# The residual moved into the output matmul of three attentions, with a new order around it

## The chip, the cores and the metric

The kernel runs on one Trainium2 chip, on its 8 cores at once. Each core has five engines with a queue of their own: TensorE (PE in the profile), VectorE (DVE), ScalarE (ACT), GpSimd (POOL) and SyncE (SP), which issues transfers here. Each core computes one of the 8 elements of the batch and no core waits for another. The metric is the device time of the slowest core in microseconds, less is better.

## The reference

One token block x of 112 x 256 per core passes through four residual steps; a context of 375 x 256 is read by the first and the third. All is float32.

```python
x = x + attention(adaLN(x), adaLN(ctx)) @ Wp + bp                  # cross-attention 0, 16 heads of 16
x = x + gate_msa * (self_attention(adaLN(x)) @ self_o_w + self_o_b)  # attention 1
x = x + attention(LN(x), ctx) @ cross_o_w + cross_o_b              # cross-attention 2
x = x + gate_mlp * (gelu(adaLN(x) @ mlp_w1 + mlp_b1) @ mlp_w2 + mlp_b2)
```

adaLN is a layer norm whose scale and shift come from a conditioning vector. So each step begins with the mean and variance of x over its 256 channels, and these need the finished sum of the step before.

## The kernel before, in words

Every engine's program is written out by hand in one order, with semaphores for all dependences. An engine takes its instructions strictly in that order, so an instruction that waits holds back everything behind it.

**Cross-attention** (a = 0 and 2, `cross_attention(a)` in the TensorE program). The 16 heads go in NG = 4 groups g of 4 heads, the 375 keys in NT = 3 chunks t of 125. For a group, `scores(a, g, u)` makes scores for two heads at a time so that VectorE can take maxima. GpSimd splits these maxima in two bfloat16 parts, `minus_maxima` turns them by the identity, and ScalarE copies them under the queries (`maxima_out`). `scores_t(a, g, t)` (L401) then computes transposed scores less the maximum, ScalarE's `exponential(a, g, t)` (L769) makes probabilities, and `values(a, g, t)` (L413, 4 matmuls, one for a head, in 32 columns each) sums the values of the three chunks into one bank, PV. There is one such bank. ScalarE's `pv_out(a, g)` (L788) copies it out for groups 0 to 2, and `values(a, g + 1, 0)`, which starts the next sum in the bank, waits for that copy (`pv_free`). VectorE's `denominators`, `inverses` and `divided` (L1008, L1015, L1022) divide by the sum of the probabilities; for the last group they read the bank itself. `output_bias(a)` (L422) opens the sum of the output projection with a row of ones times the bias, `output(a, g)` (L427) adds a group's part.

**Self-attention** (a = 1) has the same parts for 112 keys at once: `self_values(i)` (L480), `self_divided(half)` on VectorE, `self_output(half, m)` (L487) and `output_bias(1)`. Between them stand matmuls that prepare the values of cross-attention 2, `values_bias(2, t)` (L337) and `values_of_context(2, t, c)` (L342), and the gate of the last step, `gate(1)` (L312, L314).

**Between attentions.** VectorE's `residual(a)` (L1027) adds the output bank and x into x. `x_statistics(n)` takes bn_stats (L917), bn_aggr (L919) and adds epsilon (L921). GpSimd takes the power of -1/2 (L1133), `x_normalized(n)` (L927) normalizes, `x_transposes(n)` (L328) turns the result on TensorE, and ScalarE and VectorE scale one half each (L727, L936). The next projection needs both (`self_project`, L435; `project`, L355; `hidden`, L685). Between output and transposes TensorE does other work: `keys(2, m, c)` (L332) and `gate(0)` behind attention 0.

`keep_warm(bank, count)` (L302) issues small bfloat16 matmuls of the identity whose result nobody reads.

## Time and profile before

| | |
|---|---|
| time, median of 3 runs | 108.98 us (108.41 to 109.08) |
| the profiled execution's own time | 108.81 us |
| its span on the slowest core (core 1) | 106.9 us (cores 104.9 to 106.9) |
| busy: PE, PEld, DVE | 92.6, 67.3, 54.0 us |
| busy: ACT, POOL | 45.3, 28.3 us |

The span runs from the first to the last instruction of a core; what the time has beyond it, 1.9 us, lies around the program. PEld is TensorE's weight load, which overlaps its matmuls. Each of PE's float32 matmuls stands as two instructions in the trace.
### The profile page before, as it was taken

How to read it: one execution, taken by the hardware profiler on the slowest of the kernel's cores; microseconds unless marked ns; L12 is line 12 of the kernel's file. 1: busy time of each engine (PE TensorE's matmuls, PEld its weight loads, DVE VectorE, ACT ScalarE, POOL GpSimd, SP SyncE). 2: the span in 40 equal slices, each digit the busy share in tenths (PEclk: the TensorE clock that was granted, in tenths of full speed). 3: DMA queues.
4: the chain of work that ended last, by engine and by line, in shares of the span. 5: the costliest groups of instructions: out<-in, count | busy, mean ns of one | idle time of the engine just before them, and what ended most of it. 6: DMA issues, size and time to landing. Idle time of an engine off the chain costs nothing.

```text
span 106.9 us, 2946 instructions; the slowest of 8 cores (104.9 to 106.9 us)
## 1 busy us (share of the span) xinstructions
PE 92.6 (87%) x968; PEld 67.3 (63%) x968; DVE 54.0 (51%) x162; ACT 45.3 (42%) x97; POOL 28.3 (27%) x66
## 2 busy tenths in 40 slices
PE   0649978998979999969999999997999899799980
PEld 1549955776645656549767566796565554489950
DVE  1068597809297767432442244354977678530000
ACT  4103826344557860632134111325477877014420
POOL 6903200001123100158078501319843200020000
PEclk9999999999999999995999999999999999999999
DMA  0999982557999999520001550000000000000001
GB/s 14 215 240 313 313 317 79 151 153 184 373 309 326 291 324 328 163 70 3 6 3 37 147 140 6 0 0 0 6 0 0 6 3 0 6 0 0 0 0 46
DMA packets 6398, 12.21 MB, mean 114 GB/s; under 512 B 850, under 2 KB 4210, under 8 KB 6127
## 3 DMA queue, kind: packets, MB, share of 16 engines
q1 hardware_dynamic: 6172, 11.96, 37.1%
q8 instruction: 8, 0.13, 0.5%
q10 hardware_dynamic: 212, 0.07, 0.3%
q14 instruction: 6, 0.05, 0.2%
HBM read 9.56 MB, written 0.11 MB: 91 GB/s over the span
## 4 chain that ended last, share of the span: by engine, by line
PE 72%; DVE 9%; issue 6%; DMA 4%; ACT 3%; POOLq 1%; DVEq 1%; POOL 1%; ACTq 0%
PE banks L302 8%; PE banks L413 6%; PE banks L401 6%; PE banks L342 6%; PE banks L380 5%; DMA cols<-in_cols 4%; PE banks L337 4%; PE banks L685 3%; PE banks L435 3%; PE banks L691 3%; PE banks L366 3%; PE banks L427 3%; DVE minus_max L970 3%; PE banks L332 3%; PE banks L355 2%
## 5 line engine op out<-in xcount | busy, mean ns | idle before, releaser
L970 DVE TENSOR_REDUCE minus_max<-banks 112x2 f32<-112x750 f32 x16 | 14.4, 935 | 8.8 <-PE banks L380 8.7
L302 PE MATMUL banks<-ident_bf 128*128 128x128 bf16 x192 | 14.2, 238 | 2.4 <-POOL ident L1185 2.4
L769 ACT ACTIVATE prob<-banks 125x448 f32<-125x448 f32 x24 | 12.9, 545 | 5.2 <-PE banks L401 4.4
L302 PEld LDWEIGHTS banks<-ident_bf 128*128 128x128 bf16 x192 | 13.1, 108 | 3.0 <-issue 2.7
L1133 POOL TENSOR_TENSOR x_rstd<-x_veps,minus_half 112x1 f32<-112x1 f32 x4 | 2.2, 545 | 29.0 <-DVE x_veps L921 29.0
L401 PE MATMUL banks<-q_stack,k_stack 98*128 98x112 bf16 x96 | 8.5, 213 | 0.8 <-ACT q_stack L761 0.5
L413 PE MATMUL banks<-prob,values 125*32 125x112 f32 x192 | 8.8, 270 | 0.1
L1154 POOL CAST minus_max_parts<-minus_max 112x4 bf16<-112x4 f32 x8 | 2.9, 364 | 22.2 <-DVE minus_max L970 22.2
L380 PE MATMUL banks<-k_stack,q_stack 96*112 96x375 bf16 x32 | 7.5, 330 | 1.5 <-DVE minus_max L970 1.1
L401 PEld LDWEIGHTS banks<-q_stack,k_stack 98*128 98x128 bf16 x96 | 5.5, 97 | 4.7 <-issue 4.2
L1015 DVE RECIPROCAL rden<-den 128x112 f32<-128x112 f32 x8 | 6.8, 852 | 0.3 <-DVE den L1008 0.3
L748 ACT ACTIVATE q_stack<-banks 96x448 bf16<-96x448 f32 x8 | 4.3, 541 | 5.8 <-PE banks L366 5.5
L1148 POOL TENSOR_TENSOR w<-w,gate 128x256 f32<-128x256 f32 x8 | 5.5, 724 | 3.3 <-DVE parts_q L964 3.3
L756 ACT ACTIVATE values<-banks 125x256 f32<-125x256 f32 (+1 forms) x7 | 2.7, 386 | 8.5 <-PE banks L342 8.5
L884 DVE SCALAR_TENSOR_TENSOR mod_products<-mod_w,cond_silu_row 128x256 f32<-128x256 f32 x16 | 6.1, 411 | 0.2 <-ACT cond_silu_row L813 0.2
L427 PE MATMUL banks<-wo,attn_t 128*112 128x256 f32 x16 | 5.2, 404 | 0.8 <-DVE attn_t L1022 0.8
L366 PEld LDWEIGHTS banks<-parts_q,select_q 128*96 128x96 bf16 x96 | 5.4, 123 | 0.7 <-issue 0.3
L366 PE MATMUL banks<-parts_q,select_q 128*96 128x112 bf16 x96 | 5.7, 213 | 0.0
L413 PEld LDWEIGHTS banks<-prob,values 125*32 125x32 f32 x192 | 3.9, 108 | 2.6 <-issue 1.0
L380 PEld LDWEIGHTS banks<-k_stack,q_stack 96*112 96x112 bf16 x32 | 3.3, 129 | 3.0 <-issue 2.3
L761 ACT ACTIVATE q_stack<-banks 2x448 bf16<-2x448 f32 x8 | 4.3, 537 | 1.6 <-PE banks L390 1.6
L337 PE MATMUL banks<-rows,ones 1*125 1x256 f32 (+1 forms) x14 | 4.8, 422 | 0.1
(129 smaller groups left out, 161.0 us busy)
## 6 DMA issues: line engine op xcount, KB each, us to landing
k_stack<-k_parts SPq DMA_DIRECT2D x24, 93.8 KB, 2.2
mod_w<-in_mod_w SPq DMA_DIRECT2D x4, 512.0 KB, 10.0
w<-in_w SPq DMA_DIRECT2D x2, 1024.0 KB, 15.5
wo<-in_wo SPq DMA_DIRECT2D x3, 512.0 KB, 9.7
wkv<-in_wkv SPq DMA_DIRECT2D x2, 512.0 KB, 6.2
wqkv<-in_wq SPq DMA_DIRECT2D x1, 768.0 KB, 6.9
wq<-in_wq SPq DMA_DIRECT2D x2, 256.0 KB, 8.8
ada_gates<-in_ada_gates SPq DMA_DIRECT2D x1, 512.0 KB, 3.7
```

The lines of the kernel that those rows point to most:

```text
L302: pe.matmul(ps[:, bank, 0:P], sh.ident_bf[:, :], sh.ident_bf[:, :], start=True, stop=True)
L337: pe.matmul(ps[0:KEYS[a], V_BANKS[a][t], 0:C], sh.ones[0:1, 0:KEYS[a]], row(sh, f"bv{a}"), start=True, stop=False)
L342: last = pe.matmul(ps[0:KT, bank, 0:C], source[:, c, t * KT:(t + 1) * KT], sh.wkv[a][:, c, C:2 * C], start=False, stop=c == CH - 1)
L366: last = pe.matmul(ps[0:DEEP, STACK_BANK[what, g], j * T:(j + 1) * T], sh.sel[:, head % HC, w, :], sh.parts[what][:, m, w, :], start=w == ...
L380: last = pe.matmul(ps[0:T, SCORE + 2 * u + j, 0:L], sh.q_st[0:DEEP, h, :], sh.k_st[a][0:DEEP, h, 0:L], start=True, stop=True)
L401: last = pe.matmul(ps[:, SCORE_T + n % 2, j * T:(j + 1) * T], sh.k_st[a][:, h, t * KT:t * KT + P], sh.q_st[:, h, :], start=True, stop=True)
L413: last = pe.matmul(ps[j * E:(j + 1) * E, PV, 0:T], sh.v[a][:, t, g * GH + j, :], sh.prob[n % NPROB][0:KT, j * T:(j + 1) * T], start=t == 0 ...
L427: last = pe.matmul(ps[0:T, OUT_BANK[a], 0:C], sh.ot[:, g, :], sh.wo[a][:, g, :], start=False, stop=g == NG - 1)
L769: act.activation(sh.prob[n % NPROB][0:KT, :], ps[0:KT, SCORE_T + n % 2, 0:GH * T], ACT.Exp, scale=SCALE).then_inc(sg.exp_done, 1)
L884: dve.scalar_tensor_tensor(sh.product[:, o, :], sh.mod_w[i][:, o, :], 1.0, sh.silu_row[:, :], ALU.mult, ALU.mult, accum_out=sh.mod_raw[:, ...
L970: dve.tensor_reduce(sh.nmax[:, h:h + 2], ps[0:T, SCORE + 2 * u:SCORE + 2 * u + 2, 0:L], AX_X, ALU.max, negate=True).then_inc(sg.max_done, 1)
L1015: dve.reciprocal(sh.rden[n % 2][:, :], sh.den[n % 2][:, :]).then_inc(sg.den_inverted, 1)
```

## The change: what it does

Five edits.

1. TensorE adds x. `output_x(a)` multiplies the identity with x into the output bank and opens its sum; `output_bias(a)` now only adds to it. `residual(a)` is gone from VectorE.
2. bn_stats of steps 1 to 3 reads the output bank in PSUM as soon as the sum is complete. ScalarE copies the bank into x (`x_out(n)`), after bn_stats and before the normalization, which waits for it.
3. In the cross-attentions `output_x(a)` stands in group 2 in place of six fillers. In group 3 the last `scores_t` and the first `values` come before the bias row; the bias row and `output(a, 0)` stand between the three last `values`.
4. In self-attention `self_values(2)` and `self_values(3)` move ahead of the bias row and of two matmul groups of cross-attention 2.
5. 4 fillers ahead of the transposes of step 1 and 10 behind them.

```diff
--- before.py
+++ after.py
@@ -203,6 +203,7 @@
     sg.xt0_done = signal("xt0_done")
     sg.xt1_done = signal("xt1_done")
     sg.x_done = signal("x_done")
+    sg.y_done = signal("y_done")
     sg.k_psum = signal("k_psum")
     sg.k_high = signal("k_high")
     sg.k_rest = signal("k_rest")
@@ -414,12 +415,16 @@
                              start=t == 0, stop=t == NT - 1)
         last.then_inc(sg.pv_psum, 1)
 
-    def output_bias(a):
+    def output_x(a):
+
         if a == 1:
             pe.wait_ge(sg.self_max, GH)
         else:
             pe.wait_ge(sg.max_done, PAIRS * (a // 2 + 1))
-        pe.matmul(ps[0:T, OUT_BANK[a], 0:C], sh.ones[0:1, 0:T], row(sh, f"bo{a}"), start=True, stop=False)
+        pe.matmul(ps[0:T, OUT_BANK[a], 0:C], sh.ident[0:T, 0:T], sh.x[:, :], start=True, stop=False)
+
+    def output_bias(a):
+        pe.matmul(ps[0:T, OUT_BANK[a], 0:C], sh.ones[0:1, 0:T], row(sh, f"bo{a}"), start=False, stop=False)
 
     def output(a, g):
 
@@ -508,15 +513,13 @@
                 minus_maxima(a, g + 1)
             if g + 3 < NG:
                 scores(a, g + 3, 0)
+            scores_t(a, g, 2)
             if g == NG - 2:
-                keep_warm(SPARE_BANK, 6)
-            if g == NG - 1:
-                output_bias(a)
-            scores_t(a, g, 2)
-            if g == NG - 1:
-                output(a, 0)
+                output_x(a)
             values(a, g, 0)
+        output_bias(a)
         values(a, NG - 1, 1)
+        output(a, 0)
         values(a, NG - 1, 2)
         output(a, 1)
 
@@ -588,7 +591,9 @@
     keys(2, 1, 1)
     pe.wait_ge(sg.ada_gates_in, 16)
     gate(0)
+    keep_warm(QK_BANK["q", 1], 4)
     x_transposes(1)
+    keep_warm(QK_BANK["q", 1], 10)
 
 
     pe.wait_ge(sg.wq1_in, 16)
@@ -615,18 +620,19 @@
     self_minus_maxima(2)
     self_values(1)
     self_minus_maxima(3)
+    self_values(2)
+    output_x(1)
+    self_values(3)
     pe.wait_ge(sg.row_folded, 1)
     output_bias(1)
-    self_values(2)
-    values_bias(2, 0)
-    values_of_context(2, 0, 0)
-    self_values(3)
     pe.wait_ge(sg.wo1_in, 16)
     pe.wait_ge(sg.gate_folded, NG)
     self_output(0, 0)
     self_output(0, 1)
 
 
+    values_bias(2, 0)
+    values_of_context(2, 0, 0)
     values_of_context(2, 0, 1)
     values_bias(2, 1)
     self_output(1, 0)
@@ -787,6 +793,11 @@
             act.wait_ge(sg.ot_done, n - NG + 1)
         act.activation(sh.pv[:, g, :], ps[:, PV, 0:T], ACT.Copy).then_inc(sg.pv_read, 1)
 
+    def x_out(n):
+
+        act.wait_ge(sg.x_stats, n + 1)
+        act.activation(sh.x[:, :], ps[0:T, OUT_BANK[n - 1], 0:C], ACT.Copy).then_inc(sg.x_done, 1)
+
     def gate_out(i):
         act.wait_ge(sg.gate_psum, i + 1)
         act.activation(sh.gate[i][:, :], ps[:, GATE_BANK, 0:C], ACT.Copy).then_inc(sg.gate_read, 1)
@@ -836,9 +847,11 @@
     stacked_queries(0, 3)
     cross_attention(0)
 
-    for m in range(CH):
-        key_high(2, m)
-        key_full(m)
+    key_high(2, 0)
+    key_full(0)
+    x_out(1)
+    key_high(2, 1)
+    key_full(1)
     gate_out(0)
     x_modulated(1)
     for m in range(CH):
@@ -850,6 +863,7 @@
         self_exponential(i)
 
     values_out(2, 0)
+    x_out(2)
     values_out(2, 1)
     gate_out(1)
     x_modulated(2)
@@ -861,6 +875,7 @@
 
 
     act.activation(sh.warm_gelu[:, :], sh.ones[:, 0:1], ACT.Gelu_apprx_tanh).then_inc(sg.gelu_loaded, 1)
+    x_out(3)
     x_modulated(3)
     for m in range(NH):
         act.wait_ge(sg.h_psum, m + 1)
@@ -913,8 +928,8 @@
         if n == 0:
             dve.wait_ge(sg.x_in, 16)
         else:
-            dve.wait_ge(sg.x_done, n)
-        dve.bn_stats(sh.st[:, :], sh.x[:, :]).then_inc(sg.x_stats, 1)
+            dve.wait_ge(sg.out_psum, n)
+        dve.bn_stats(sh.st[:, :], sh.x[:, :] if n == 0 else ps[0:T, OUT_BANK[n - 1], 0:C]).then_inc(sg.x_stats, 1)
         dve.wait_ge(sg.x_stats, n + 1)
         dve.bn_aggr(sh.mv[:, :], sh.st[:, :]).then_inc(sg.x_aggr, 1)
         dve.wait_ge(sg.x_aggr, n + 1)
@@ -924,6 +939,7 @@
         dve.wait_ge(sg.x_rstd, n + 1)
         if n > 0:
             dve.wait_ge(sg.xt_psum, 2 * n)
+            dve.wait_ge(sg.x_done, n)
         dve.tensor_scalar(sh.xn[:, :], sh.x[:, :], sh.mv[:, 0:1], sh.rstd[:, 0:1], ALU.subtract, ALU.mult).then_inc(sg.xn_done, 1)
 
     def x_modulated(n):
@@ -1020,11 +1036,6 @@
         if a > 0 and g == 0:
             dve.wait_ge(sg.out_psum, a)
         dve.tensor_tensor(sh.ot[:, g, :], outputs(g), sh.rden[n % 2][:, :], ALU.mult).then_inc(sg.ot_done, 1)
-
-    def residual(a):
-        dve.wait_ge(sg.out_psum, a + 1)
-        dve.wait_ge(sg.xn_done, a + 1)
-        dve.tensor_tensor(sh.x[:, :], ps[0:T, OUT_BANK[a], 0:C], sh.x[:, :], ALU.add).then_inc(sg.x_done, 1)
 
     def cross_attention(a):
         i = (MOD_MSA, MOD_MLP)[a // 2]
@@ -1053,7 +1064,6 @@
         divided(a, 2)
         inverses(a, 3)
         divided(a, 3)
-        residual(a)
 
     dve.memset(sh.seed[:, :], 0.0).then_inc(sg.seed_set, 1)
     dve.memset(sh.scaled[:, :, D:E], 0.0).then_inc(sg.self_pads_set, 1)
@@ -1106,7 +1116,6 @@
     dve.wait_ge(sg.self_pads_set, 1)
     for half in range(2):
         self_divided(half)
-    residual(1)
 
     x_statistics(2)
     x_normalized(2)
@@ -1124,7 +1133,7 @@
     x_modulated(3)
     dve.wait_ge(sg.y_psum, 1)
     dve.wait_ge(sg.xn_done, NA + 1)
-    dve.tensor_tensor(sh.x[:, :], ps[0:T, PV, 0:C], sh.x[:, :], ALU.add).then_inc(sg.x_done, 1)
+    dve.tensor_tensor(sh.x[:, :], ps[0:T, PV, 0:C], sh.x[:, :], ALU.add).then_inc(sg.y_done, 1)
 
 
 def gpsimd_program(pool, sh, sg):
@@ -1267,7 +1276,7 @@
     sp.dma_start(sh.w1[:, :, :], ins["w1"]).then_inc(sg.w1_in, 16)
     for m in range(CH):
         stack_keys(2, m)
-    sp.wait_ge(sg.x_done, NA + 1)
+    sp.wait_ge(sg.y_done, 1)
     sp.dma_start(out, sh.x[:, :]).then_inc(sg.stored, 16)
     sp.wait_ge(sg.stored, 16)
```

TensorE, group 2's end and group 3 of cross-attention 0. L413 is `values` (prob3 to prob5 for the last three), L422 the bias row, L427 `output`. Before:

```order
L413 MATMUL banks<-prob2,values0 32x112 x3
L422 MATMUL banks<-rows,ones 112x256 [waits max_done]
L401 MATMUL banks<-q_stack,k_stack0 128x112 [waits nm_done,exp_done]
L401 MATMUL banks<-q_stack,k_stack0 128x112 x3
L427 MATMUL banks<-wo0,attn_t 112x256 [waits ot_done]
L413 MATMUL banks<-prob3,values0 32x112 [waits pv_read,exp_done]
L413 MATMUL banks<-prob3,values0 32x112 x3
L413 MATMUL banks<-prob4,values0 32x112 [waits exp_done]
L413 MATMUL banks<-prob4,values0 32x112 x3
L413 MATMUL banks<-prob5,values0 32x112 [waits exp_done]
L413 MATMUL banks<-prob5,values0 32x112 x3
L427 MATMUL banks<-wo0,attn_t 112x256 [waits ot_done]
```

And now, with all lines moved by one to five (L402 is `scores_t`, L414 `values`, L427 the bias row, L432 `output`):

```order
L414 MATMUL banks<-prob2,values0 32x112 x3
L402 MATMUL banks<-q_stack,k_stack0 128x112 [waits nm_done,exp_done]
L402 MATMUL banks<-q_stack,k_stack0 128x112 x3
L414 MATMUL banks<-prob3,values0 32x112 [waits pv_read,exp_done]
L414 MATMUL banks<-prob3,values0 32x112 x3
L427 MATMUL banks<-rows,ones 112x256
L414 MATMUL banks<-prob4,values0 32x112 [waits exp_done]
L414 MATMUL banks<-prob4,values0 32x112 x3
L432 MATMUL banks<-wo0,attn_t 112x256 [waits ot_done]
L414 MATMUL banks<-prob5,values0 32x112 [waits exp_done]
L414 MATMUL banks<-prob5,values0 32x112 x3
L432 MATMUL banks<-wo0,attn_t 112x256 [waits ot_done]
```

The same instructions stand in both; the bias row and an output went from ahead of the three `values` to between them. The wait on `pv_read` now comes directly behind `scores_t`.

TensorE in self-attention, before (L480 `self_values`, L487 `self_output`):

```order
L422 MATMUL banks<-rows,ones 112x256 [waits row_folded,self_max]
L480 MATMUL banks<-prob2,values1 32x112 [waits self_exp]
L480 MATMUL banks<-prob2,values1 32x112 x3
L337 MATMUL banks<-rows,ones 125x256
L342 MATMUL banks<-wkv2,ctx_t 125x256
L480 MATMUL banks<-prob3,values1 32x112 [waits self_exp]
L480 MATMUL banks<-prob3,values1 32x112 x3
L487 MATMUL banks<-wo1,attn_t 112x256 [waits wo1_in,gate_folded,self_ot]
L487 MATMUL banks<-wo1,attn_t 112x256 [waits self_ot]
L342 MATMUL banks<-wkv2,ctx_t 125x256
L337 MATMUL banks<-rows,ones 125x256
L487 MATMUL banks<-wo1,attn_t 112x256 [waits self_ot] x2
```

And now (L424 is the new `output_x`, L485 `self_values`, L492 `self_output`):

```order
L485 MATMUL banks<-prob2,values1 32x112 [waits self_exp]
L485 MATMUL banks<-prob2,values1 32x112 x3
L424 MATMUL banks<-x_tokens,ident 112x256 [waits self_max]
L485 MATMUL banks<-prob3,values1 32x112 [waits self_exp]
L485 MATMUL banks<-prob3,values1 32x112 x3
L427 MATMUL banks<-rows,ones 112x256 [waits row_folded]
L492 MATMUL banks<-wo1,attn_t 112x256 [waits wo1_in,gate_folded,self_ot]
L492 MATMUL banks<-wo1,attn_t 112x256 [waits self_ot]
L338 MATMUL banks<-rows,ones 125x256
L343 MATMUL banks<-wkv2,ctx_t 125x256 x2
L338 MATMUL banks<-rows,ones 125x256
L492 MATMUL banks<-wo1,attn_t 112x256 [waits self_ot] x2
```

Ahead of the last two output matmuls stands all that stood there before and one matmul group more, L424.

## Rows read from the trace of the kernel before

**Rows 1.** The page: shares of the chain that ended last.
```profile
PE 72%; DVE 9%; issue 6%; DMA 4%; ACT 3%; POOLq 1%; DVEq 1%; POOL 1%; ACTq 0%
```

**Rows 2.** Cores: span and mean granted clock.
```profile
core 1: 106.9 us, clock 0.984
core 4: 106.2 us, clock 1.000
```

**Rows 3.** Timelines, self projection on core 1, then core 4. Start, length, engine, work, idle.
```profile
47.53 3.63 PE L435 MATMUL banks<-x_t,wqkv 128*128 128x112 f32 x16 [0.76 <-DVE x_t L936]
...
48.60 2.01 PE L435 MATMUL banks<-x_t,wqkv 128*128 128x112 f32 x16 [0.75 <-DVE x_t L936]
```

**Rows 4.** Timeline of core 1, weight loads at the end of cross-attention 0.
```profile
37.93 0.16 PEld L413 LDWEIGHTS banks<-prob,values 125*32 125x32 f32 x8
38.26 0.27 PEld L422 LDWEIGHTS banks<-rows,ones 1*112 1x112 f32 x2 [0.17 <-issue]
38.87 0.21 PEld L401 LDWEIGHTS banks<-q_stack,k_stack 98*128 98x128 bf16 x4 [0.34 <-issue]
39.04 0.28 PEld L427 LDWEIGHTS banks<-wo,attn_t 128*112 128x112 f32 x2
39.66 0.59 PEld L413 LDWEIGHTS banks<-prob,values 125*32 125x32 f32 x24 [0.34 <-issue]
40.42 0.27 PEld L427 LDWEIGHTS banks<-wo,attn_t 128*112 128x112 f32 x2 [0.17 <-issue]
```

**Rows 5.** The same stretch, ScalarE and VectorE.
```profile
38.60 0.26 ACT L788 ACTIVATE pv<-banks 128x112 f32<-128x112 f32 x1
39.40 0.55 ACT L769 ACTIVATE prob<-banks 125x448 f32<-125x448 f32 x1 [0.54 <-PE banks L401]
40.69 0.01 DVE L1008 LOAD_MASK_SELECT den<-banks  x1 [0.33 <-PE banks L413]
```

**Rows 6.** Timeline of core 1, cross-attention 2, group 1 to 2.
```profile
84.97 0.27 ACT L788 ACTIVATE pv<-banks 128x112 f32<-128x112 f32 x1
85.45 0.19 PEld L413 LDWEIGHTS banks<-prob,values 125*32 125x32 f32 x8 [0.27 <-issue]
```

**Rows 7.** Timeline of core 1, from the residual to the transposes of step 1.
```profile
43.41 0.42 DVE L1027 TENSOR_TENSOR x_tokens<-banks,x_tokens 112x256 f32<-112x256 f32 x1 [1.00 <-PE banks L427]
43.93 0.43 DVE L917 BATCH_NORM_STATS2 x_stats<-x_tokens 112x6 f32<-112x256 f32 x1
45.05 1.13 PE L314 MATMUL banks<-ada_gates,cond_silu 128*128 128x256 f32 x4
45.83 0.41 DVE L927 TENSOR_SCALAR x_norm<-x_tokens,x_mv,x_rstd 112x256 f32<-112x256 f32 x1 [0.93 <-POOL x_rstd L1133]
46.27 0.38 ACT L792 ACTIVATE gate<-banks 128x256 f32<-128x256 f32 x1 [0.64 <-PE banks L314]
46.39 0.39 PE L328 MATMUL banks<-ident,x_norm 112*128 112x112 f32 x2 [0.21 <-DVE x_norm L927]
```

**Rows 8.** Timeline of core 1, self-attention's output and the transposes of step 2.
```profile
58.42 0.27 PEld L422 LDWEIGHTS banks<-rows,ones 1*112 1x112 f32 x2
...
63.40 0.70 PEld L487 LDWEIGHTS banks<-wo,attn_t 128*112 128x112 f32 x4 [0.33 <-issue]
...
66.99 0.29 PEld L337 LDWEIGHTS banks<-rows,ones 1*125 1x125 f32 x2 [0.33 <-issue]
...
67.69 0.38 PE L328 MATMUL banks<-ident,x_norm 112*128 112x112 f32 x2
```

**Rows 9.** Timeline of core 1, behind cross-attention 2.
```profile
89.00 1.28 ACT L863 ACT_TABLE_LOAD   x1
...
92.78 2.41 PE L302 MATMUL banks<-ident_bf 128*128 128x128 bf16 x40
...
95.40 0.38 PE L328 MATMUL banks<-ident,x_norm 112*128 112x112 f32 x2 [0.21 <-DVE x_norm L927]
```

**Rows 10.** The chain of waits of core 1, an output between two key matmuls.
```profile
41.73 0.43 PE banks L427 x2
```

## The prediction

> **What bounds the kernel.** I read the chain of waits first. TensorE holds 72% of it [rows 1], in every stage, so a change pays only where it shortens TensorE's queue or a wait that TensorE really makes. Next came the cores. Core 1 sets the end with 106.9 us at a mean clock of 0.984; core 4, at a clock of 1.000 throughout, needs 106.2 us [rows 2]. The timelines say why: the self projection, 16 matmul instructions, takes 3.63 us on core 1 and 2.01 us on core 4 [rows 3]. Just ahead of it TensorE had stood idle for 0.76 us, and core 1 ran the projection at the lower of its two clock levels. That costs core 1 1.62 us. Core 4 began the projection 1.07 us later for reasons of an earlier stage, so without the slow clock the kernel's end would go from 106.9 to 106.2 us only.
>
> Then I read, for each residual step, which of two things the transposes wait for: VectorE's normalization or TensorE's own queue. In step 1 they start at 46.39 us, released by x_norm, but the gate matmuls ahead of them end at 46.18 us, so TensorE has only 0.2 us of slack [rows 7]. In step 2 they follow the row at 66.99 us directly, with no wait recorded [rows 8]. In step 3 the fillers end at 92.78 + 2.41 = 95.19 us and the transposes start at 95.40 us [rows 9], 0.2 us again. This is what the reader should see: the statistics chain and TensorE's filling work are nearly equally long, three times over.
>
> **The change part by part**, on core 1's times.
>
> *Residual off VectorE.* From L1027's start to L917's start is 43.93 - 43.41 = 0.52 us [rows 7]; it goes three times. bn_stats then reads PSUM rather than SBUF; the nearest rows are 0.42 us for L1027 with a PSUM operand and 0.41 us for L927 without [rows 7], so I take 0, at most 0.05. ScalarE's copy is the size of L792's, 0.38 us, and has from bn_stats' end, 44.36 us, to x_norm's start, 45.83 us [rows 7]: it is hidden by GpSimd's root and the steps around it, with about 0.9 us to spare after 0.2 us of release. In step 3 the copy stands behind the GELU table load, 89.00 to 90.28 us [rows 9], long over by then. Whether Copy after GELU needs another load no row shows: between 0 and 1.28 us, less the spare 0.9, so 0 to 0.4 us. I take 0, since the trace has no load for a Copy after Exp. ScalarE: Activation LUTs of the Trainium skill, section "Table sets", says that cheap functions such as copy are in every set; by it the term is 0 as well, and by the other bound the time would be 0.4 us more.
>
> *The x matmul.* A float32 matmul of 256 columns by a 112-wide weight costs TensorE 0.61 us when it stands alone among small ones (38.26 to 38.87) or 0.62 us (39.04 to 39.66) [rows 4]. In the cross-attentions it replaces six fillers of 2.41/40 = 0.06 us each [rows 9] and lands ahead of a wait for ScalarE. I take 0 there. In self-attention nothing is taken away for it: plus 0.61 us.
>
> *The tail of a cross-attention.* Today TensorE runs bias, last scores, output and then all 12 values matmuls, from 38.26 to 40.42 us without a stall [rows 4]. Now the first values matmul of group 3 comes directly behind the last scores, and it needs the PV bank, which `pv_out` frees. That copy runs from 38.60 to 38.86 us [rows 5]. It is not earlier than today, because it waits in ScalarE's queue for exponentials that the change leaves alone. A weight load follows such a copy after 85.45 - 85.24 = 0.21 us [rows 6], so this one stands at 39.07 us, while the scores, which begin at 38.26 once the bias row is out of their way, load for 0.21 us [rows 4] and are through by about 38.5: half a microsecond of new idle time, which the bias row used to fill. From there, by the steps of [rows 4]: 0.33 for four values matmuls alone (37.93 to 38.26), 0.61 bias, 0.33, 0.62 output, 0.33 gives 41.29 us for the next weight load. Today that is 40.42 us. **Plus 0.87 us**, of it some 0.24 because three separate groups cost 0.99 us where one run of them took 40.42 - 39.66 = 0.76. The last exponential does start 0.5 us earlier (it sat idle 0.54 us for the scores [rows 5]), but the matmul that reads it is now held by the bias row and an output, so that gain is not used. VectorE's last denominators, at 40.69 us [rows 5], wait for the same matmul and move with it. The pattern repeats in cross-attention 2 within 0.02 us.
>
> *Step 1.* Everything TensorE has between its tail and the transposes, up to the gate, moves by 0.87 us: the gate ends at 47.05 us. Four new fillers add 0.24. The transposes stand at 47.29 us instead of 46.39: **plus 0.9 us**. The statistics side would move only by 0.87 - 0.52 = 0.35 us, so the freed 0.52 is not paid out. The ten fillers behind the transposes, 0.6 us, lie in the 0.76 us that TensorE waits there [rows 3] and cost nothing; they take away the idle time ahead of the projection, and I expect the clock to stay up: minus 1.62 us for core 1, nothing for core 4.
>
> *Self-attention.* The second values end earlier, but the last two output matmuls at 63.40 us were bound by TensorE's queue, and the queue from 58.42 to 63.40 us [rows 8] keeps all its work, plus 0.61. Behind them come two value matmuls, the gate and the row at 66.99 us, then the transposes without slack [rows 8]. Statistics move by 0.61 - 0.52 = 0.09, the queue by 0.61. Contiguous values matmuls save a little: **plus 0.55 us**.
>
> *Step 3.* Queue plus 0.87, less 0.2 slack and a little more by rounding of modelled ends: **plus 0.6 us**, against 0.35 us on the statistics' side.
>
> **Sum.** 0.9 + 0.55 + 0.6 = 2.05 us on every core. Core 4 goes to 108.25 us and core 1 to 106.9 - 1.62 + 2.05 = 107.3. Core 4 sets the end, and with the 1.9 us around the span the time is 110.2 us. The profiled execution's own time was 108.81 us, 0.17 under the median of 108.98, which is within the spread of the runs shown.
>
> **Rivals.**
>
> *Weights come ahead (chance 0.28).* An output between two key matmuls costs 0.43 us, not 0.61 [rows 10], since its weights are loaded during the one before. If the isolated matmuls did so in their new places, 0.18 us would go for each: tails 0.87 - 0.36 = 0.51, step 1 plus 0.54, self-attention plus 0.37, step 3 plus 0.24, sum 1.15, time 109.3 us: no measurable change. Against it, the very neighbours, values on both sides, show 0.61 and idle weight loads of 0.34 us [rows 4]. TensorE: Matmul & The Clock Gate of the Trainium skill, section "Step-by-step: what each phase is for", has TensorE pull a weight load ahead of matmuls in flight when row groups don't conflict or it goes to the background buffer; applied to all of them it would be this rival, and rows 4 agree with it only in part.
>
> *The statistics chain decides (0.12), the case of a faster kernel.* If the queue had slack ahead of each transposes, so that the 0.5 us idle and the extra matmul drowned in it, three residuals would go: minus 1.56 us, core 4 at 104.6, time 106.5 us. The point is 0.35 us of slack behind each tail; the rows show 0.2, 0 and 0.2.
>
> *The clock still falls (0.15).* The new 0.5 us holes in TensorE, or a phase that fillers don't reach, put a core at the lower level again: core 1 at 106.9 + 2.05 = 108.95, time 110.9 us. For it: no row shows that 0.76 us alone was the reason, as cores with the same wait kept their clock. Against: the long bfloat16 filler runs elsewhere kept it.
>
> **How the numbers follow.** Forecast 0.45 at 110.2 us. What measurement can tell is 1%, 107.9 to 110.1 us. The forecast is just over that edge, so I count 0.32 of its 0.45 as slower and 0.13 as same; the third rival 0.13 slower, 0.02 same; the first 0.26 same, 0.02 faster; the second 0.11 faster, 0.01 same. Faster 0.13, same 0.42, slower 0.45. The range takes in the first rival, most of the third and the table bound, and leaves out the second: 107.7 to 111.0 us.
>
> **What would show it.** In the changed trace: the first values matmul of group 3 waiting about 0.5 us on ScalarE's `pv_out`; the last one about 0.9 us later, counted from group 3's first scores; the transposes of steps 1 and 2 directly behind TensorE's own work, none released by x_norm; L424 at 0.6 us in self-attention; ScalarE's copies inside the root's time; self projection at 2.0 us on all cores. It is wrong if transposes still wait for x_norm, or if an isolated float32 matmul steps by 0.43 us.

## The result and the profile after

The changed kernel takes 110.6 us (median of 4 executions, 109.61 to 111.65); the kernel before took 108.97 us beside it. The ratio is 1.016, with a 95% interval of 1.009 to 1.023. The change makes the kernel slower, by 1.6% at the middle of that interval; whether it reaches 2% stays open. The forecast of 110.2 us came from a sum of 2.05 us per core. The times alone cannot say whether those terms are the real ones.

The page after is of an execution that took 111.65 us; executions like it, over 1.5% above the fastest of their kernel or with one half of the chip slowed, are left out of the ratios here and below. Here are the granted clock in its 40 slices, the chain's shares, and the group of `values` with its idle time:

```profile
PEclk9999999999999999999999999999999955559999
...
PE 78%; issue 5%; ACT 5%; DVE 5%; DMA 3%; DVEq 0%; ACTq 0%
...
L414 PE MATMUL banks<-prob,values 125*32 125x112 f32 x192 | 10.0, 281 | 1.0 <-ACT pv L794 0.9
```

TensorE's share of the chain rose from 72% to 78% [rows 1]. `values` now waits 0.9 us in all for ScalarE's copy. The four slices with a 5 are a clock fall. The cores show which ones have it; here a core with an undisturbed clock, then the one that set the end:

```profile
core 1: 108.4 us, clock 1.000
...
core 7: 109.8 us, clock 0.953
```

So two things must be kept apart: what every core pays, and what a clock fall adds on some. For the first I cut the kernel into stretches between events that every version has. Each number comes from timelines of one profiled execution and holds for the cores at full clock to within 0.15 us. The events are the third `pv_out` copy of a cross-attention ("pv"), the first transposes matmul of a step ("T1" to "T3"), the first self projection ("P"), the first matmul of the MLP, and VectorE's last addition.

| us | pv to T1 | T1 to P | P to T2 | T2 to pv | pv to T3 | rest | pv to the end |
|---|---|---|---|---|---|---|---|
| before | 7.79 | 1.13 | 18.54 | 19.94 | 7.77 | 8.55 | 63.7 |
| after | 8.54 | 1.12 | 19.16 | 20.06 | 8.31 | 8.53 | 65.7 |

The five differences are +0.75, 0, +0.62, +0.12 and +0.54, together 2.0 us. What lies ahead of the first column differs among cores and executions: that copy stood between 37.4 and 40.8 us in the profiled executions of all kernels here, before among them.

The last group of cross-attention 0 on core 1, which answers to [rows 4] and [rows 5]. Columns: start, length, engine, line, work, idle time and its releaser.

```profile
39.69 0.37 PE L402 MATMUL banks<-q_stack,k_stack 98*128 98x112 bf16 x4
40.53 0.40 PE L414 MATMUL banks<-prob,values 125*32 125x112 f32 x8 [0.47 <-ACT pv L794]
40.86 0.68 PE L427 MATMUL banks<-rows,ones 1*112 1x256 f32 x2
41.47 0.40 PE L414 MATMUL banks<-prob,values 125*32 125x112 f32 x8
41.80 0.69 PE L432 MATMUL banks<-wo,attn_t 128*112 128x256 f32 x2
42.41 0.40 PE L414 MATMUL banks<-prob,values 125*32 125x112 f32 x8
42.74 0.69 PE L432 MATMUL banks<-wo,attn_t 128*112 128x256 f32 x2
...
40.02 0.26 ACT L794 ACTIVATE pv<-banks 128x112 f32<-128x112 f32 x1
...
43.02 0.01 DVE L1024 LOAD_MASK_SELECT den<-banks  x1 [1.24 <-PE banks L414]
```

The new hole is in the second row. From the copy's start at 40.02 us to the last output's matmul it takes 2.72 us, where it took 40.42 - 38.60 = 1.82 us by the weight loads before. VectorE waits for the last `values` 1.24 us.

Step 1 on the same core, which answers to [rows 7] and [rows 3]:

```profile
47.37 1.13 PE L315 MATMUL banks<-ada_gates,cond_silu 128*128 128x256 f32 x4
48.34 0.39 PE L303 MATMUL banks<-ident_bf 128*128 128x128 bf16 x4
48.56 0.36 PE L329 MATMUL banks<-ident,x_norm 112*128 112x112 f32 x2
48.76 0.72 PE L303 MATMUL banks<-ident_bf 128*128 128x128 bf16 x10
49.67 1.00 PE L440 MATMUL banks<-x_t,wqkv 128*128 128x112 f32 x7 [0.19 <-DVE x_t L952]
...
45.66 0.43 DVE L932 BATCH_NORM_STATS2 x_stats<-banks 112x6 f32<-112x256 f32 x1 [0.92 <-PE banks L432]
...
47.63 0.41 DVE L943 TENSOR_SCALAR x_norm<-x_tokens,x_mv,x_rstd 112x256 f32<-112x256 f32 x1 [0.99 <-POOL x_rstd L1142]
...
46.18 0.38 ACT L799 ACTIVATE x_tokens<-banks 112x256 f32<-112x256 f32 x1
```

The transposes (L329) wait for nothing. bn_stats reads PSUM in 0.43 us, as it read SBUF [rows 7]. ScalarE's copy ends at 46.56 us, a microsecond ahead of x_norm.

### The profile page after: what moved, and what is told of

The parts are those of the page before. It is cut to its first block, busy times and chain, and to the rows that moved or that the text cites. A ratio compares the mean times of both kernels' runs of the same rounds, so it can differ in the third digit from the quotient of the medians.

```text
span 109.8 us, 2962 instructions; the slowest of 8 cores (106.9 to 109.8 us)
## 1 busy us (share of the span) xinstructions
PE 97.8 (89%) x976; PEld 69.6 (63%) x976; DVE 52.7 (48%) x159; ACT 46.0 (42%) x100; POOL 28.2 (26%) x66
## 3 DMA queue, kind: packets, MB, share of 16 engines
q1 hardware_dynamic: 6172, 11.96, 35.7%
## 4 chain that ended last, share of the span: by engine, by line
PE 78%; issue 5%; ACT 5%; DVE 5%; DMA 3%; DVEq 0%; ACTq 0%
PE banks L303 11%; PE banks L414 6%; PE banks L432 6%; PE banks L343 5%; PE banks L381 5%; PE banks L402 5%; PE banks L338 4%; PE banks L333 4%; PE banks L691 3%; DMA cols<-in_cols 3%; PE banks L697 3%; PE banks L367 3%; DVE minus_max L986 3%; PE banks L356 2%; PE banks L315 2%
## 5 line engine op out<-in xcount | busy, mean ns | idle before, releaser
L303 PE MATMUL banks<-ident_bf 128*128 128x128 bf16 x194 | 16.2, 256 | 2.4 <-POOL ident L1194 2.4
L303 PEld LDWEIGHTS banks<-ident_bf 128*128 128x128 bf16 x194 | 15.3, 119 | 3.3 <-issue 3.1
L414 PE MATMUL banks<-prob,values 125*32 125x112 f32 x192 | 10.0, 281 | 1.0 <-ACT pv L794 0.9
L402 PE MATMUL banks<-q_stack,k_stack 98*128 98x112 bf16 x96 | 8.5, 213 | 0.7 <-ACT q_stack L767 0.5
L402 PEld LDWEIGHTS banks<-q_stack,k_stack 98*128 98x128 bf16 x96 | 5.4, 97 | 4.4 <-issue 3.7
L414 PEld LDWEIGHTS banks<-prob,values 125*32 125x32 f32 x192 | 4.0, 110 | 5.2 <-issue 3.7
L432 PE MATMUL banks<-wo,attn_t 128*112 128x256 f32 x16 | 7.0, 542 | 0.1
L738 ACT ACTIVATE k_parts<-banks,cols 128x375 bf16<-128x375 f32 x4 | 2.3, 575 | 7.2 <-PE banks L333 7.2
```

What stands on the lines that cost most here:

```text
L303: pe.matmul(ps[:, bank, 0:P], sh.ident_bf[:, :], sh.ident_bf[:, :], start=True, stop=True)
L402: last = pe.matmul(ps[:, SCORE_T + n % 2, j * T:(j + 1) * T], sh.k_st[a][:, h, t * KT:t * KT + P], sh.q_st[:, h, :], start=True, stop=True)
L414: last = pe.matmul(ps[j * E:(j + 1) * E, PV, 0:T], sh.v[a][:, t, g * GH + j, :], sh.prob[n % NPROB][0:KT, j * T:(j + 1) * T], start=t == 0 ...
L432: last = pe.matmul(ps[0:T, OUT_BANK[a], 0:C], sh.ot[:, g, :], sh.wo[a][:, g, :], start=False, stop=g == NG - 1)
```

## The experiments

**First: one part at a time.** e3 keeps the move of the residual and the x matmuls, and has the tail, the self-attention's order and the fillers of before. e2 is the kernel before with the new tails alone. e1 is the changed kernel with the old tail, e4 the changed kernel with its hole filled. The edits of e1 and e4 are shown against the changed kernel, that of e2 against the kernel before:

```diff
 e1
+            if g == NG - 1:
+                output_bias(a)
             scores_t(a, g, 2)
             if g == NG - 2:
                 output_x(a)
+            if g == NG - 1:
+                output(a, 0)
             values(a, g, 0)
-        output_bias(a)
         values(a, NG - 1, 1)
-        output(a, 0)
         values(a, NG - 1, 2)
 e2
-            if g == NG - 1:
-                output_bias(a)
             scores_t(a, g, 2)
-            if g == NG - 1:
-                output(a, 0)
             values(a, g, 0)
+        output_bias(a)
         values(a, NG - 1, 1)
+        output(a, 0)
         values(a, NG - 1, 2)
 e4
             if g == NG - 2:
                 output_x(a)
+            if g == NG - 1:
+                keep_warm(SPARE_BANK, 8)
             values(a, g, 0)
```

> The changed kernel with group 3's tail in both cross-attentions in its old order (bias row, last scores, output, then the 12 values matmuls together); x stays on TensorE, ScalarE's copy, self-attention's order and the 14 fillers stay. Theory (the tail costs 0.87 us twice, since values wait for the PV bank): against the kernel before, step 1 within 0.1 us (TensorE's queue ends at 46.4 instead of 46.2 us), self-attention plus 0.55, step 3 minus 0.1: plus 0.5 us on a core, about 108.5 to 109.3 us, 1.3 to 2 us under the changed kernel, and no fall of the clock in the tails. Rival (the x matmul and the copy from PSUM are what costs, the order is neutral): it stays with the changed kernel at 110 to 111 us.

> The kernel before with the new order of the two cross-attention tails alone; the residual stays on VectorE, nothing else changes. Theory: the last values matmul comes 0.87 us later in each tail, and here the statistics chain behind it moves by the same 0.87, so plus 1.7 us on a core, 110.3 to 111 us, the 0.47 us wait for ScalarE's copy in front of group 3's first values matmul as in the changed kernel. Rival (order neutral): 109.0 us.

> The kernel before with the residual alone moved: x by TensorE (in place of the six fillers in the cross-attentions, ahead of the bias row in self-attention), ScalarE's copy, bn_stats from PSUM; orders and fillers of before otherwise. Theory (TensorE's queue ends just behind the statistics chain in all three steps, so the 0.52 us are not paid out): step 1 minus 0.1 to 0.2, self-attention plus 0.5 to 0.6, step 3 minus 0.1 to 0.3: plus 0.2 us on a core, within 0.5% of before, and the self projection at the lower clock on some cores as before. Rival (the statistics chain decides): minus 1.0 to 1.6 us, 107.5 to 108 us.

> The changed kernel with 8 fillers between the last scores and the first values matmul of group 3, in the 0.47 us in which TensorE waits for ScalarE's copy. Theory (that hole lets the clock fall in the second tail): the values matmul starts at the same time or under 0.1 us later, fewer or no cores at the lower clock between 88 and 98 us, spans of cores with a full clock as in the changed kernel, 107 to 107.5 us, time 109.3 to 110 us. Rival (the clock falls there for another reason, such as the isolated small matmuls of the split tail): the same cores' number and times as in the changed kernel, 110.6 us.

Measured, with the ratio to the kernel before of the same chip and its 95% interval:

| | us | ratio | pv to T1 | T1 to P | P to T2 | T2 to pv | pv to T3 | pv to the end |
|---|---|---|---|---|---|---|---|---|
| e1 | 108.41 | 0.995 (0.991 to 1.000) | 7.63 | 1.12 | 19.08 | 20.14 | 7.40 | 63.9 |
| e2 | 110.93 | 1.020 (1.013 to 1.027) | 8.70 | 1.13 | 18.54 | 19.94 | 8.69 | 65.5 |
| e3 | 107.60 | 0.990 (0.987 to 0.994) | 7.41 | 1.23 | 18.95 | 20.04 | 7.39 | 63.6 |
| e4 | 109.87 | 1.013 (1.007 to 1.019) | 8.54 | 1.11 | 19.15 | 20.06 | 8.31 | 65.7 |

The table separates the parts. The tail costs 8.70 - 7.79 = 0.91 us in step 1 and 0.92 us in step 3 (e2 against before), and 0.91 us again on top of everything else (after against e1). The residual's move gives 0.38 us in each of the two (e3 against before). The fillers cost 7.63 - 7.41 = 0.22 us up to T1, of which 0.11 us come back before P. So step 1 is 0.91 - 0.38 + 0.22 = 0.75 us and step 3 is 0.92 - 0.38 = 0.54 us: exactly what the changed kernel shows. The x matmul in self-attention costs 0.41 us in e3 (18.95 against 18.54). The new order of that stage adds 0.13 us (e1).

Two expectations missed. e1 came out at 108.41 us, just under its range of 108.5 to 109.3, since step 1 gained 0.16 us and step 3 gained 0.37 us where I had put 0.1 at most. I had put e3 within 0.5% of the kernel before and with its clock falls; it is 1.0% faster and has none. Its time lies in the rival's range, 107.5 to 108 us, but its stretches do not: they add up to 0.16 us less than before, not to 1.0 to 1.6.

**The clock.** In the profiled execution after, the cores that lost their clock lost it in the second tail. Core 7, TensorE:

```profile
86.39 0.37 PE L402 MATMUL banks<-q_stack,k_stack 98*128 98x112 bf16 x4
87.23 0.40 PE L414 MATMUL banks<-prob,values 125*32 125x112 f32 x8 [0.47 <-ACT pv L794]
87.56 0.70 PE L427 MATMUL banks<-rows,ones 1*112 1x256 f32 x2
88.19 0.60 PE L414 MATMUL banks<-prob,values 125*32 125x112 f32 x8
88.72 1.20 PE L432 MATMUL banks<-wo,attn_t 128*112 128x256 f32 x2
89.84 0.60 PE L414 MATMUL banks<-prob,values 125*32 125x112 f32 x8
90.38 3.31 PE L432 MATMUL banks<-wo,attn_t 128*112 128x256 f32 x6
```

The same core in stretches (window; busy time and count of each engine; granted clock, then DMA):

```profile
84.00:87.00 3.00, 2.53 (x39) 1.24 (x37) 1.94 (x9) 2.67 (x8) 0.00 (x0) 1.00 0.01 3
87.00:88.00 1.00, 0.77 (x10) 0.45 (x10) 0.66 (x3) 0.98 (x2) 0.00 (x0) 1.00 0.00 0
88.00:90.00 2.00, 2.00 (x16) 0.81 (x18) 0.49 (x1) 0.96 (x2) 0.00 (x0) 0.52 0.00 0
```

```profile
38.68 0.37 PE L402 MATMUL banks<-q_stack,k_stack 98*128 98x112 bf16 x4
38.89 0.61 PE L303 MATMUL banks<-ident_bf 128*128 128x128 bf16 x8
39.52 0.40 PE L414 MATMUL banks<-prob,values 125*32 125x112 f32 x8
```

A core-execution is one core in one execution. I count those with a mean clock of 0.985 or less: 12 of 32 after, 0 of 32 in e4, 19 of 40 in e2, 1 of 80 in e1, 0 of 48 in e3, 36 of 120 in the runs of before beside them. Without the executions left out of the ratios they are 7 of 24, 0 of 32, 15 of 32, 0 of 64, 0 of 48 and 28 of 104. e4 keeps the split tail and its isolated matmuls, so the hole in the tail, and not the split, is what the clock falls behind in the changed kernel. Where in an execution a core falls is seen in the profiled ones alone. In e2 both kinds stand side by side: cores 3, 4 and 6 lose it in the self projection as core 1 did before [rows 3], core 7 in the second tail.

**Second: is it TensorE's queue that ends each wait?** All four build on e3, the better half.

```diff
 e5
-    keep_warm(WARM_BANK, 40)
+    keep_warm(WARM_BANK, 34)
     x_transposes(3)
 e6 (and bn_stats of step 2 reads x in SBUF again)
-    output_x(1)
-    x_out(2)
+    residual(1)
 e7 (and 34 for 40 fillers as in e5; a bank for each gate, whose bias row is now gate_bias; output_bias(1)
     between self_values(2) and (3); values of cross-attention 2 behind self_output(1, 1); ScalarE's order to match)
     gate(0)
     x_transposes(1)
+    gate_bias(0)
 ...
+    output_x(1)
     self_values(0)
 ...
-    gate(1)
-    values_bias(2, 2)
+    keep_warm(SPLIT_BANK["q2", 1], 8)
     x_transposes(2)
-    keep_warm(SPLIT_BANK["q2", 0], 12)
+    values_bias(2, 2)
 ...
     project("q2", 1)
-    keep_warm(IDLE_SCORE_BANK, 24)
+    gate(1)
+    gate_bias(1)
 e8
-            if g == NG - 1:
-                output_bias(a)
             scores_t(a, g, 2)
 ...
             if g == NG - 1:
-                output(a, 0)
+                output_bias(a)
             values(a, g, 0)
         values(a, NG - 1, 1)
         values(a, NG - 1, 2)
+        output(a, 0)
         output(a, 1)
```

> The kernel with the residual alone moved off VectorE (e3), with 34 instead of 40 fillers ahead of the transposes of step 3. In e3 these start 7.39 us behind the third pv_out of cross-attention 2, though the statistics chain got 0.59 us shorter and they started at 7.77 us before; the theory is that TensorE's own queue, the fillers, ends there. Six fillers are 0.36 us by their mean, so the transposes should start where the statistics allow it, 7.77 - 0.59 = 7.18 us, and the kernel should take 0.2 us less than e3: 107.4 us. Rival: the chain of VectorE and GpSimd already ends at 7.39, and nothing changes.

> e3 with the self-attention's residual added by VectorE again: no matmul of x with the identity there, no copy by ScalarE; the two cross-attentions keep theirs. Theory: between the self projection and the transposes of step 2 TensorE's queue decides, so the matmul costs its whole length and the residual on VectorE nothing: projection to transposes 18.95 to 18.54 us, 0.4 us off e3, about 107.2 us. Rival: VectorE's addition stands on the chain again, and this stretch grows by up to 0.5 us.

> e3 with TensorE's queue relieved where it ends the wait of the residual steps. The gate's bias row of step 1 goes behind the transposes (ScalarE modulates x ahead of copying the gate); in self-attention the x matmul comes ahead of the values, the values of cross-attention 2 behind the self outputs, and the second gate behind the second projection of q2, where 24 fillers stood; 12 fillers ahead of that go as well, 8 come ahead of the transposes; step 3 has 34 fillers instead of 40. If TensorE's queue decides the three starts, as the theory has it, step 1 starts at about 7.2 us behind pv_out instead of 7.41, projection to transposes falls from 18.95 to about 17 us, step 3 by 0.2 us, against 0.1 to 0.2 us more in cross-attention 2: about 105.7 us. Rival: the statistics chain ends these waits, then at most 0.3 us is gained; or the removed fillers leave holes behind which the clock falls, then up to 1.6 us of it goes back on some cores.

> e3 with another tail in the cross-attentions: last scores first, then the bias row, which fills the wait for pv_out, then all twelve values matmuls in one run, and both outputs behind them. It keeps what the tested change was after, the last values early, without its 0.47 us hole and without splitting the values into three groups. Theory: the last values end about 0.5 us earlier and the denominators with them, but TensorE's queue to the transposes keeps all its work, so step 1 and step 3 stay at 7.4 us and the time at 107.6 us. Rival: the earlier values shorten the path, 0.4 to 0.5 us each, 106.7 us.

| | us | ratio | pv to T1 | T1 to P | P to T2 | T2 to pv | pv to T3 | pv to the end |
|---|---|---|---|---|---|---|---|---|
| e5 | 107.64 | 0.990 (0.987 to 0.993) | 7.41 | 1.23 | 18.95 | 20.06 | 7.26 | 63.5 |
| e6 | 107.46 | 0.987 (0.983 to 0.991) | 7.41 | 1.23 | 18.61 | 19.73 | 7.40 | 62.9 |
| e7 | 106.02 | 0.975 (0.971 to 0.980) | 7.27 | 1.14 | 16.88 | 20.67 | 7.26 | 61.9 |
| e8 | 107.58 | 0.990 (0.987 to 0.993) | 7.32 | 1.23 | 18.95 | 20.04 | 6.97 | 63.0 |

e5 gives 0.13 us of the 0.2: the queue did end that wait, but the statistics follow closely, and the median doesn't tell it. In e6 the x matmul's absence gives 0.34 us in its stretch. There the transposes start 0.56 us behind the start of x_norm, the distance that they have where a wait for it is recorded (46.39 - 45.83 us [rows 7]), so in e6 the statistics decide. In e3 the distance is 1.01 us, and the queue decides. The 0.3 us that also vanish from the next stretch, whose code is the same, I can't attribute. In e3 one of ScalarE's exponentials meets a 0.37 us wait for `values` that e6 lacks, but the kernel before lacks it too and takes 19.94 us. e7 pays out: 2.07 us less between P and T2, 1.7 us from end to end. Its cost is larger than the 0.1 to 0.2 us that I had written: T2 to pv grew by 0.63.

e8 misses my expectation in one place, and that teaches the most. I had taken TensorE's fillers to end step 3, and step 3 fell by 0.43 us. Core 4, e8, the output stage behind the last `values`:

```profile
86.19 0.78 PE L414 MATMUL banks<-prob,values 125*32 125x112 f32 x24
86.91 1.65 PE L432 MATMUL banks<-wo,attn_t 128*112 128x256 f32 x6
...
87.75 0.85 DVE L1030 RECIPROCAL rden<-den 128x112 f32<-128x112 f32 x1
88.71 0.28 DVE L1037 TENSOR_TENSOR attn_t<-banks,rden 128x112 f32<-128x112 f32 x1
...
89.13 0.66 PE L432 MATMUL banks<-wo,attn_t 128*112 128x256 f32 x2 [0.57 <-DVE attn_t L1037]
```

The last output waits 0.57 us for VectorE's last division. The kernels before and after have the same wait, 0.58 us; on core 1 after it stands at 93.76 us. The queue that is "full" up to T3 is thus itself started by VectorE, and VectorE by the last `values`. Bringing those forward without a hole is worth 0.43 us there; in step 1, where the key matmuls stand between the outputs, 0.1 us.

**Third: together.**

```diff
 e9: e7 with the tail of e8, and on GpSimd
-    for k in range(5):
+    for k in range(4):
         fold_rows_of(1, sh.w2, k)
     maximum_parts(2, 0)
-    for k in range(5, NH):
+    for k in range(4, NH):
 e10: e9 with the edit of e6
 e11: e9, and on GpSimd
-    for k in range(4, NH):
+    for k in range(4, 6):
         fold_rows_of(1, sh.w2, k)
+    maximum_parts(2, 1)
+    for k in range(6, NH):
+        fold_rows_of(1, sh.w2, k)
 e12: the kernel before
     x_transposes(1)
+    keep_warm(QK_BANK["q", 1], 10)
```

> e7 and the tail of e8 in one kernel, and in GpSimd's program four instead of five of the products of w2 with the gate ahead of the first parts of the maxima of cross-attention 2. In e7 the stretch from the transposes of step 2 to the third pv_out of cross-attention 2 grew from 20.04 to 20.67 us; TensorE waits 0.77 us there for these parts, 0.20 in e3, since the products start later with the later gate. Theory: with one product (0.69 us) less ahead of them the stretch returns to about 20.1 us; step 1 goes from 7.27 to 7.17 us and step 3 from 7.25 to 6.83 us, as e8's tail moved the statistics there by 0.1 and 0.43 us: about 1.1 us off e7, 104.9 us. Rival: e7 and e8 gain at the same places and don't add, or TensorE waits for something else than GpSimd: no less than 105.7 us.

> e9 with the self-attention's residual on VectorE again, without the x matmul and ScalarE's copy there: the edit of e6, but with room in TensorE's queue. In e6 it gave 0.35 us between the self projection and the transposes of step 2, while the statistics came 0.12 us later. Theory: with room the transposes follow the statistics, so the same edit now makes the stretch 0.1 us longer. Rival: the queue still decides and the edit gives 0.3 us again.

> e9 with GpSimd's eight products of w2 with the gate spread otherwise: four ahead of the first parts of the maxima of cross-attention 2, two between the first and the second, two behind. In e9 the wait for the first parts fell from 0.77 to 0.20 us as expected, but TensorE then waits 0.64 us for the second ones, behind four products, and the stretch from the transposes of step 2 to the third pv_out stayed at 20.71 us. Theory: the stretch falls to about 20.15 us, that is 0.55 us off e9. Rival: another wait takes its place, for the third group's parts or for ScalarE, and less than 0.2 us is gained.

> The kernel before with one edit: ten fillers behind the transposes of step 1, where TensorE waits 0.76 us for x_t ahead of the self projection. In the kernel before the self projection ran at the lower clock on core 1, and one or more cores show a lower mean clock in most executions. Theory: this wait is what the clock falls behind, so with it filled the stretch from the self projection to the transposes of step 2 is 18.54 us on every core and mean clocks of 0.985 or less vanish; the kernel's time falls by at most 0.6 us, since the core that sets the end often kept its clock. Rival: the clock falls for another reason, and cores at about 20.1 us remain.

| | us | ratio | pv to T1 | T1 to P | P to T2 | T2 to pv | pv to T3 | pv to the end |
|---|---|---|---|---|---|---|---|---|
| e9 | 105.72 | 0.972 (0.966 to 0.977) | 7.17 | 1.14 | 16.87 | 20.71 | 6.82 | 61.4 |
| e10 | 106.47 | 0.976 (0.971 to 0.982) | 7.17 | 1.13 | 17.47 | 20.50 | 6.82 | 61.8 |
| e11 | 105.28 | 0.966 (0.962 to 0.971) | 7.17 | 1.13 | 16.88 | 20.10 | 6.82 | 60.8 |
| e12 | 108.27 | 0.997 (0.993 to 1.000) | 7.79 | 1.14 | 18.54 | 20.02 | 7.78 | 63.8 |

e9's T1 and T3 are as expected to 0.01 us; T2 to pv is not, and the time is 105.72 us where I had written 104.9. TensorE's first and second wait for parts of the maxima, core 4, in e7, in e9, in e11:

```profile
73.47 0.36 PE L391 MATMUL banks<-ident_bf,minus_max_parts 112*2 112x112 bf16 x4 [0.77 <-POOL minus_max_parts L1165]
...
76.05 0.36 PE L391 MATMUL banks<-ident_bf,minus_max_parts 112*2 112x112 bf16 x4
```

```profile
72.76 0.36 PE L391 MATMUL banks<-ident_bf,minus_max_parts 112*2 112x112 bf16 x4 [0.20 <-POOL minus_max_parts L1164]
...
76.03 0.36 PE L391 MATMUL banks<-ident_bf,minus_max_parts 112*2 112x112 bf16 x4 [0.64 <-POOL minus_max_parts L1164]
```

```profile
72.39 0.36 PE L391 MATMUL banks<-ident_bf,minus_max_parts 112*2 112x112 bf16 x4 [0.20 <-POOL minus_max_parts L1164]
...
74.96 0.36 PE L391 MATMUL banks<-ident_bf,minus_max_parts 112*2 112x112 bf16 x4
```

Moving one product behind the first parts only moved the wait to the second ones. e11 spreads them: the second wait is gone, the first stays at 0.20 us, and the stretch falls by 0.61 us. e11 beats both kernels; it takes 3.4% less than the kernel before.

e10 refutes its own theory by its size, and turns the sign of e6. The same edit gave 0.34 us between P and T2 without room in TensorE's queue; with room it costs 0.60 us, because the transposes now follow the statistics:

```profile
64.33 0.38 PE L329 MATMUL banks<-ident,x_norm 112*128 112x112 f32 x2 [0.68 <-DVE x_norm L943]
```

I had put it at 0.1 us since e6's statistics came only 0.12 us later; there the missing matmul brought the outputs forward at the same time. In e9 it stands ahead of the values, and taking it away from there brings nothing forward: bn_stats starts 0.59 us later, by the whole residual (14.93 instead of 14.34 us behind the self projection's start, core 4).

e12 confirms where the kernel before loses its clock: no core-execution of 96 at 0.985 or less, against 29 of 136 of before beside it (19 of 104 without the executions left out), with all stretches at the full-clock length. The kernel's time falls by 0.35%, at the edge of what is measurable (0.993 to 1.000).

## Why the prediction came out as it did

*The tail: right.* The hole is at its place and of its size (0.47 us waited, half a microsecond predicted), the steps behind it are 0.33 and 0.61 us, and each tail costs 0.91 us against 0.87. The rival "Weights come ahead" is out: no float32 matmul between `values` stepped by 0.43 us (40.86 to 41.47, 41.80 to 42.41), while an output among the key matmuls does, as before (43.89 to 44.33, on core 1). TensorE: Matmul & The Clock Gate of the Trainium skill, section "Step-by-step: what each phase is for", has weight loads pulled ahead of matmuls in flight when row groups don't conflict or the load goes to the background buffer. Taken for all of these matmuls, as in the rival, that would have given 0.43 us where the trace shows 0.61; the trace agrees with it at the outputs among the key matmuls.

*Step 1 and step 3: 0.75 and 0.54 us instead of 0.9 and 0.6.* The step that failed is the slack of 0.2 us. I took the gate's end as start plus length, 46.18 us [rows 7], and the fillers' end as 95.19 us [rows 9]. Where nothing is waited for, as in the rows after, the next instruction starts 48.34 - 47.37 = 0.97 us behind a gate of "1.13 us". Ends are modelled; the pitch is the measure. By it the slack was 46.39 - 45.05 - 0.97 = 0.37 us, and e3 gained just 0.38. For the 40 fillers the rows after give 97.20 - 94.96 = 2.24 us, and 95.40 - 92.78 - 2.24 = 0.38 us of slack [rows 9]:

```profile
94.96 2.41 PE L303 MATMUL banks<-ident_bf 128*128 128x128 bf16 x40
...
97.20 0.36 PE L329 MATMUL banks<-ident,x_norm 112*128 112x112 f32 x2
```

"The freed 0.52 is not paid out" was therefore wrong too: 0.38 us of it (the statistics came 0.59 us earlier, e3) was paid, twice. The four fillers were 0.22 us, as the 0.24 said, but only half of it reached the projection.

*Self-attention: 0.62 us instead of 0.55, and partly by luck.* L424 does cost TensorE 0.62 us, but that is not what the stretch grew by. e3, with the matmul alone, grew by 0.41 us: L424 starts 0.10 us earlier than the bias row did and steps by 0.58 us there, so the queue moved by 0.48 us, and 0.07 us of that lay in slack. For step 2 was not without slack either. Core 4 before:

```profile
66.44 0.69 PE L337 MATMUL banks<-rows,ones 1*125 1x256 f32 x2
67.14 0.39 PE L328 MATMUL banks<-ident,x_norm 112*128 112x112 f32 x2
...
66.58 0.41 DVE L927 TENSOR_SCALAR x_norm<-x_tokens,x_mv,x_rstd 112x256 f32<-112x256 f32 x1 [0.93 <-POOL x_rstd L1133]
```

The transposes stand 0.70 us behind the row, in e3 and after 0.62 to 0.63 us, and 0.56 us behind x_norm, as in step 1. The saving by contiguous `values` didn't show; e1 puts the new order at 0.13 us of cost. The last 0.08 us, between e1 and the changed kernel, stay open, and so do 0.12 us behind T2 that the sum had not.

*bn_stats, the copy, the table: right.* The copy behind the Gelu load took 0.38 us with no second load. This agrees with ScalarE: Activation LUTs of the Trainium skill, section "Table sets", which has copy in every set:

```profile
89.65 1.28 ACT L877 ACT_TABLE_LOAD   x1
...
95.05 0.38 ACT L799 ACTIVATE x_tokens<-banks 112x256 f32<-112x256 f32 x1 [3.90 <-DVE x_stats L932]
```

*Which core, and the clock: partly wrong.* The self projection kept its clock on every core, as forecast, and e12 shows that such fillers end the falls of the kernel before. Whether the changed kernel needs them is not shown: e3 has none there and kept its clock too. But I let core 4 set the end because it began the projection 1.07 us later, as if that belonged to core 4. It belongs to one execution: in the one after, core 1 has the latest third copy, 40.02 us, and a span of 108.4 where I wrote 107.3. And the third rival, "The clock still falls", at 0.15, did occur, beside the forecast and not instead of it: on five cores of the profiled execution, at the new hole, and on one to three cores in each of the other three, at places that no trace shows. The ratios of e4 and of the changed kernel, 1.013 and 1.016, put its price at some 0.3 us, within the intervals. I had called the holes a mere possibility because no row showed that a wait was the reason.

*The sum.* 2.0 us per core against 2.05 is closer than its terms: step 1 and step 3 were 0.2 us too dear together, self-attention and what follows 0.2 us too cheap. Misses of both signs cancelled, which is luck. The times move by 1.6 us only. The kernel before paid for clock falls of its own (e12: 0.35%, 0.4 us), the changed kernel for its own (some 0.3 us), and from the start of VectorE's last addition to the end of the span it is 2.76 to 3.00 us before and 2.62 to 2.69 us after, some 0.2 us that the table doesn't hold: 2.0 - 0.4 + 0.3 - 0.2 = 1.7 us. Why that end got shorter no run shows; e3 has it as well. So of the 1.0% that e3 gains, 1.1 us, the stretches give 0.2, e12's effect 0.4 and the end 0.2 us. The rest, 0.3 us, lies ahead of the third copy or in the intervals, and no run settles it.

## What to carry to other kernels

Before moving work to the engine that sets the end, look at what each wait really follows, and measure slack as the pitch between starts in a place without a wait, not from drawn ends; the same edit gave 0.34 us and cost 0.60 us, depending on room in that queue. A result can be produced earlier only if what its instruction waits for comes earlier too: here the bias row was the work that covered the wait for a bank, and "last values first" paid only in the order scores, bias row, all values. When a wait is removed from an in-order engine by shifting its work, look at the next consumer of that engine before you count the gain.

## What the runs showed of the hardware

The clock falls behind two holes in TensorE's work, on some cores and in some executions only, and filling the hole ends it: 12 of 32 core-executions to 0 of 32 with eight small matmuls in 0.47 us, 29 of 136 to 0 of 96 with ten in 0.76 us. I had not expected that the length of the wait does not decide. e3, e5 and e8 wait 0.87 us ahead of the self projection, longer than the kernel before, and show no fall in 144 core-executions. e6 has the same wait and none in six executions; its seventh, of 120.48 us, has cores 4 to 7 at 0.80 to 0.82, a fall of another size, which the kernel before shows as well (121.17 us) and which I leave aside. Core 4, e3:

```profile
48.34 2.01 PE L440 MATMUL banks<-x_t,wqkv 128*128 128x112 f32 x16 [0.87 <-ACT x_t L733]
```

e3, e5 and e8 differ from the kernel before by the short wait ahead of the transposes, 0.2 us, which they lack; e2 has both waits and the falls. But e7 waits 0.52 us ahead of the transposes and shows none in 32, and e12 has other waits of 0.42 and 0.58 us (ahead of the first `values` of self-attention and of the last output) and none in 96. Which pattern of waits it takes, these runs don't say.
